# A depthwise convolution folded into the weights of the up-projection ahead of it, in the last layer of a fused decoder

**Trace summary.** How to read it: one execution, slowest core, us unless ns; L and a number is a source line. 1 busy time by engine, 2 the same in 40 slices (tenths; PEclk the granted TensorE clock), 3 DMA queues, 4 the chain that set the end, 5 groups by cost and what they waited for, 6 DMA issues and landing times.

```text
span 1152.2 us, 24800 instructions
## 1 busy us (share of the span) xinstructions
PE 896.8 (78%) x8714; PEld 731.1 (63%) x8714; DVE 594.9 (52%) x1736; ACT 540.3 (47%) x967; POOL 198.3 (17%) x228
## 2 busy tenths in 40 slices
PE   3399999674299999799889999647999999863443
PEld 2266666333299889798889899535776667641222
DVE  4345665465431414141313225337777778767887
ACT  1423323230176667476757667523444444445542
POOL 7111100000304232222222222220101111000000
PEclk9999999886599999899989999779999999985555
DMA  5633120085113232222223222332233332000000
GB/s 146 150 92 93 53 51 1 10 275 150 55 56 94 67 99 63 82 61 84 82 64 90 73 76 85 113 87 54 76 93 93 93 92 79 8 1 0 9 10 19
DMA packets 106122, 85.82 MB, mean 74 GB/s; under 512 B 10512, under 2 KB 96272, under 8 KB 106000
## 3 DMA queue, kind: packets, MB, share of 16 engines
q1 hardware_dynamic: 101584, 74.71, 22.8%
q0 software_dynamic: 4416, 9.45, 2.8%
HBM read 53.28 MB, written 29.80 MB: 72 GB/s over the span
## 4 chain that ended last, share of the span: by engine, by line
PE 47%; DVE 20%; POOL 9%; DMA 8%; issue 8%; ACT 6%; SPq 1%; ACTq 0%; POOLq 0%; DVEq 0%
PE bank L1323 7%; PE bank L1313 7%; POOL slots_x L1137 4%; POOL scratch_b L1145 3%; PE bank L529 3%; PE bank L454 3%; DVE nmax L613 3%; PE bank L439 3%; PE bank L466 3%; PE bank L463 3%; DVE x_all L595 2%; PE bank L431 2%; DMA rest<-slots_x 2%; PE bank L435 2%; PE bank L459 2%
## 5 line engine op out<-in xcount | busy, mean ns | idle before, releaser
L1313 PE MATMUL bank<-qkp 128*128 128x128 f32 x1472 | 201.0, 280 | 8.2 <-ACT qkp L1339 3.4
L1323 PE MATMUL bank<-big,qkp 128*128 x1472 | 199.4, 279 | 6.7 <-ACT qkp L1345 5.9
L544 ACT ACTIVATE scratch_e<-bank,score_scale 128x1024 f32<-128x1024 f32 x96 | 107.0, 1115 | 205.5 <-PE bank L466 205.5
L1313 PEld LDWEIGHTS bank<-qkp 128*128 128x128 f32 x1472 | 183.4, 196 | 12.3 <-issue 6.8
L1323 PEld LDWEIGHTS bank<-big,qkp 128*128 128x128 f32 x1472 | 181.6, 194 | 9.8 <-issue 9.5
L1362 DVE COPY qkp<-bank 128x128 f32<-128x128 f32 x184 | 53.4, 290 | 239.4 <-PE bank L1304 201.2
L613 DVE TENSOR_REDUCE nmax<-bank 128x8 f32<-128x1024 f32 x96 | 117.4, 1223 | 100.1 <-PE bank L439 99.5
L1339 ACT COPY qkp<-big 128x512 f32 x184 | 113.7, 618 | 89.0 <-issue 63.7
L1345 ACT ACTIVATE qkp<-bank 128x512 f32<-128x512 f32 x184 | 109.2, 593 | 38.6 <-PE bank L1313 30.1
L463 PE MATMUL bank<-big 128*128 128x128 bf16 x768 | 106.9, 220 | 0.0
L466 PE MATMUL bank<-mt_sb,m_rows 128*128 128x128 bf16 x768 | 106.9, 220 | 0.0
(11 more groups left out here) (252 smaller groups left out, 1388.4 us busy)
## 6 DMA issues: line engine op xcount, KB each, us to landing
rest<-slots_x SPq DMA_DIRECT2D x40, 256.0 KB
big<-parts_q SPq DMA_DIRECT2D x72, 128.0 KB
big<-parts_k SPq DMA_DIRECT2D x72, 128.0 KB
slots_y<-scratch_b SPq DMA_DIRECT2D x20, 256.0 KB
slots_y<-chunks SPq DMA_DIRECT2D x20, 256.0 KB
parts_q<-qkp SPq DMA_DIRECT2D x12, 384.0 KB, 2.5
parts_k<-qkp SPq DMA_DIRECT2D x12, 384.0 KB, 2.6
big<-in_L_ffn_W SPq DMA_DIRECT2D x1, 4096.0 KB, 21.5
```

The source lines that it names most:

```text
L544: act.activation(probs[g % 2][:, 1024 * half:1024 * half + 1024], bank[1][:, :], ACT.Exp, scale=score_scale[:, s:s + 1]).then_inc(exp_done, 1)
L1313: mm = pe.matmul(pb(2 + j % 2)[:, P * c:P * c + P], w1_block[j % 2][:, P * c:P * c + P], xsT_sb[j % 2], start=True, stop=True, skip_group_ ...
L1323: mm = pe.matmul(pb(6 + j % 2)[:, 0:D], hT_sb[j % 2][:, P * c:P * c + P], w2_sb[:, bass.ds(e + P * c, D)], start=(c == 0), stop=(c == FC - 1))
```

**Starting point.**

| what | value |
| --- | --- |
| time, median of 3 runs | 1155.71 us (1153.63 to 1157.63) |
| time of the profiled execution | 1153.98 us, span 1152.2 us |
| TensorE matmul busy (PE) | 896.8 us, 78% |
| VectorE busy (DVE) | 594.9 us, 52% |
| ScalarE busy (ACT) | 540.3 us, 47% |
| TensorE clock granted, last four of 40 slices of the span | 5 tenths in each |

**Reference program.**

```python
def act_quant(x):
    scale = 127.0 / jnp.clip(jnp.max(jnp.abs(x), axis=-1, keepdims=True), 1e-05)
    return jnp.clip(jnp.round(x * scale), -128, 127) / scale
def weight_quant(w):
    scale = 1.0 / jnp.clip(jnp.mean(jnp.abs(w)), 1e-05)
    return jnp.clip(jnp.round(w * scale), -1, 1) / scale
def bit_linear(x, w):
    xq = x + jax.lax.stop_gradient(act_quant(x) - x)
    wq = w + jax.lax.stop_gradient(weight_quant(w) - w)
    return jnp.einsum('bsd,hd->bsh', xq, wq)
...
h = bit_linear(x, w1)
h = depthwise_conv1d(h.transpose(0, 2, 1), conv_w, conv_b)   # 3 taps along the tokens, padded by 1
h = h.transpose(0, 2, 1)
h = jax.nn.silu(h)
return bit_linear(h, w2)
...
x = _layernorm(x + _L1_ffn_ref(x, L1_ffn_w1, L1_ffn_conv_w, L1_ffn_conv_b, L1_ffn_w2), axis=-1)
```

**Modification.** The three taps are multiplied into the ternary weights once, in steps 14 to 16 of the first attention: ScalarE makes diagonals of the taps, TensorE spreads them over the partitions, VectorE multiplies; three F32 matrices are kept. In the last feed-forward part TensorE turns the rounded activations by an F32 matmul with a diagonal of their scales, ScalarE copies the result into a tile with a zero column on either side of each sequence, and for each block three F32 matmuls over shifted windows of that tile add up in PSUM. ScalarE reads SiLU with the bias from PSUM. VectorE has no part in the convolution.

```diff
...
         w0 = sb("w0", [P, 4, D])
         row_bias = sb("row_bias", [P, 3, D])
-        f1t = sb("f1t", [P, FF], BF16)
+        w1taps = sb("w1taps", [P, 3, FF])
         f2t = sb("f2t", [P, FC, D], BF16)
...
                 pe.wait_ge(build_free, nbuild(NCH, "x"))
                 pe.matmul(pb(6)[:, 0:2], ones[:, :], wsc[:, 0:2], start=True, stop=True).then_inc(abs_total, 1)
+            if step in TAP_STEPS:
+
+                j = step - TAP_STEPS[0]
+                pe.wait_ge(f1_made, 1)
+                pe.wait_ge(taps_diag, j + 1)
+                if j:
+                    pe.wait_ge(taps_made, j)
+                for k in range(FC):
+                    mm = pe.matmul(pb(6)[:, P * k:P * k + P], ones[:, :], tap_diag[j % 2][:, P * k:P * k + P],
+                                   start=True, stop=True, skip_group_check=True)
+                mm.then_inc(taps_rows, 1)
+
+        def ternary_act(act, step):
+
+            if step + 1 in TAP_STEPS:
+                j = step + 1 - TAP_STEPS[0]
+                if j == 0:
+                    act.wait_ge(late_loaded, 16 * LATE)
+                if j >= 2:
+                    act.wait_ge(taps_rows, j - 1)
+                for k in range(FC):
+                    ins = act.activation(tap_diag[j % 2][:, P * k:P * k + P], ident[:, :], ACT.Copy,
+                                         scale=conv_w[:, k, j:j + 1])
+                ins.then_inc(taps_diag, 1)
         def prep_dve(dve, link):
...
             link(dve.reciprocal(score_scale[:, 0:1], score_scale[:, 0:1]))
         TERNARY_STEP = 3 * CB
+        TAP_STEPS = range(TERNARY_STEP + 2, TERNARY_STEP + 5)
+        tap_diag = [chunks[:, 7, :], chunks[:, 6, :]]
         def ternary_dve(dve, link, step):
...
             if step in (TERNARY_STEP + 1, TERNARY_STEP + 2):
                 n = step - TERNARY_STEP - 1
-                f, t = ((f1nat, f1t[:, :]), (f2nat, f2t[:, :, :].rearrange("p c d -> p (c d)")))[n]
+                f, t = ((f1nat, f1nat), (f2nat, f2t[:, :, :].rearrange("p c d -> p (c d)")))[n]
                 link(dve.tensor_scalar(f, f, wsc[:, 4 + n:5 + n], MAGIC, ALU.mult, ALU.add))
                 link(dve.tensor_scalar(f, f, MAGIC, 1.0, ALU.subtract, ALU.min))
-                link(dve.tensor_scalar(t, f, -1.0, None, ALU.max))
+                if n:
+                    link(dve.tensor_scalar(t, f, -1.0, None, ALU.max))
+                else:
+                    dve.tensor_scalar(t, f, -1.0, None, ALU.max).then_inc(f1_made, 1)
+            if step in TAP_STEPS:
+                j = step - TAP_STEPS[0]
+                dve.wait_ge(f1_made, 1)
+                dve.wait_ge(taps_rows, j + 1)
+                dve.tensor_tensor(w1taps[:, j, :], f1nat, pb(6), ALU.mult).then_inc(taps_made, 1)
...
-        hp = [scratch_b[:, 528 * c:528 * c + 520].rearrange("p (b t) -> p b t", b=CB) for c in range(FC)]
-        xq_f, diag = chunks[:, 6, :], chunks[:, 7, :]
-        inv_rows = scratch_b[:, 3136:3648]
-        hc = [scratch_b[:, 3648 + 512 * n:4160 + 512 * n] for n in range(2)]
+        xpad = [scratch_b[:, 528 * n:528 * n + 520].rearrange("p (b t) -> p b t", b=CB) for n in range(2)]
+        xq_f, diag, xq_r = chunks[:, 6, :], chunks[:, 7, :], chunks[:, 5, :]
         q_f = [scratch_b[:, 4672 + 512 * n:5184 + 512 * n] for n in range(2)]
         magic_t = scratch_b[:, 5700:5701]
         hs = [big[:, 2048 * n:2048 * n + 2048].rearrange("p (c t) -> p c t", c=FC) for n in range(2)]
-        xq_b, xqT_b = (chunks[:, 5, 256 * k:256 * k + 256].bitcast(BF16) for k in range(2))
         hq_b = [scratch_e[:, 2560 + 256 * n:2816 + 256 * n].bitcast(BF16) for n in range(2)]
...
                 n, j = k // CB, k % CB
                 b = 4 + j % 2
-                pe.wait_ge(silu_made, FC * n + FC)
+                if j == 0:
+                    pe.wait_ge(b_free[2], fb(2, n, 1) + 1)
+                    pe.wait_ge(b_free[3], fb(3, n, 1) + 1)
                 pe.wait_ge(b_free[b], fb(b, n, j // 2))
...
             def up_first(n):
                 pe.wait_ge(xq_made, n + 1)
+                pe.wait_ge(diag_made, n + 1)
                 pe.wait_ge(b_free[0], fb(0, n))
                 for j in range(CB):
-                    mm = pe.transpose(pb(0).bitcast(BF16)[:, P * j:P * j + P], xq_b[:, P * j:P * j + P], ident_b[:, :])
+                    mm = pe.matmul(pb(0)[:, P * j:P * j + P], xq_r[:, P * j:P * j + P], diag[:, P * j:P * j + P],
+                                   start=True, stop=True, skip_group_check=True)
                 mm.then_inc(b_ready[0], 1)
-
-                pe.wait_ge(diag_made, n + 1)
-                pe.wait_ge(b_free[1], fb(1, n))
-                pe.matmul(pb(1), ones[:, :], diag, start=True, stop=True).then_inc(b_ready[1], 1)
                 pe.wait_ge(b_free[0], fb(0, n) + 1)
             def up(n, c):
+
                 b = 2 + c % 2
                 pe.wait_ge(b_free[b], fb(b, n, c // 2))
-                pe.matmul(pb(b), f1t[:, P * c:P * c + P], xqT_b, start=True, stop=True).then_inc(b_ready[b], 1)
+                for j in range(3):
+                    mm = pe.matmul(four(pb(b)), w1taps[:, j, P * c:P * c + P], xpad[n % 2][:, :, j:j + P],
+                                   start=(j == 0), stop=(j == 2))
+                mm.then_inc(b_ready[b], 1)
             for k in steps:
...
             ins.then_inc(xq_scaled, 1)
             if n:
-                act.wait_ge(b_ready[1], fb(1, n))
+                act.wait_ge(b_ready[0], fb(0, n))
             for j in range(CB):
...
                 if n < NCH and c == 0:
                     act.wait_ge(b_ready[0], fb(0, n) + 1)
-                    act.copy(xqT_b, pb(0).bitcast(BF16)[:, 0:512]).then_inc(b_free[0], 1)
-                    act.wait_ge(b_ready[1], fb(1, n) + 1)
-                    for b in (2, 3):
-                        act.wait_ge(b_free[b], fb(b, n))
-                    act.copy(inv_rows, pb(1)).then_inc(b_free[1], 1)
+                    act.copy(xpad[n % 2][:, :, 1:P + 1], four(pb(0))).then_inc(b_free[0], 1)
                 if 0 <= k < NSEQ:
                     scaled(k)
                 if 0 <= k - 1 < NSEQ:
                     turned(k - 1)
                 if n < NCH:
-                    act.wait_ge(b_free[2 + c % 2], fb(2 + c % 2, n, c // 2) + 1)
-                    if FC * n + c >= 2:
-                        act.wait_ge(silu_made, FC * n + c - 1)
-                    act.activation(four(hc[c % 2]), hp[c][:, :, 0:P], ACT.Identity, bias=conv_b[:, c:c + 1],
-                                   scale=conv_w[:, c, 0:1]).then_inc(tap_made, 1)
-                if 0 <= k + CB < NSEQ:
-                    n1, c1 = (k + CB) // CB, (k + CB) % CB
-                    act.wait_ge(conv_made, FC * n1 + c1 + 1)
-                    act.activation(hs[n1 % 2][:, c1, :], hc[c1 % 2], ACT.Silu).then_inc(silu_made, 1)
+                    b = 2 + c % 2
+                    act.wait_ge(b_ready[b], fb(b, n, c // 2) + 1)
+                    act.activation(hs[n % 2][:, c, :], pb(b), ACT.Silu, bias=conv_b[:, c:c + 1]).then_inc(b_free[b], 1)
                 if c == CB - 2 and n + 1 < NCH:
...
             if n:
                 dve.wait_ge(b_ready[0], fb(0, n))
-            dve.tensor_scalar(xq_b, xq_f, MAGIC, 127.0, ALU.subtract, ALU.min).then_inc(xq_made, 1)
+            dve.tensor_scalar(xq_r, xq_f, MAGIC, 127.0, ALU.subtract, ALU.min).then_inc(xq_made, 1)
         def ffn_dve(dve, link, steps):
...
                     dve.tensor_scalar(q[:, 0:1], q[:, 3:4], 127.0, None, ALU.mult).then_inc(qscale_made, 1)
                     link(dve.tensor_scalar(q[:, 1:2], q[:, 2:3], 1.0 / 127.0, wsc[:, 3:4], ALU.mult, ALU.mult))
-                if n < NCH:
-                    b = 2 + c % 2
-                    if c == 0:
-                        dve.wait_ge(b_free[1], fb(1, n) + 1)
-                    dve.wait_ge(b_ready[b], fb(b, n, c // 2) + 1)
-                    dve.tensor_tensor(hp[c][:, :, 1:P + 1], four(pb(b)), four(inv_rows), ALU.mult).then_inc(b_free[b], 1)
-                if 0 <= k + CB < NSEQ:
-
-                    n1, c1 = (k + CB) // CB, (k + CB) % CB
-                    t = four(hc[c1 % 2])
-                    dve.wait_ge(tap_made, FC * n1 + c1 + 1)
-                    link(dve.scalar_tensor_tensor(t, hp[c1][:, :, 1:P + 1], conv_w[:, c1, 1:2], t, ALU.mult, ALU.add))
-                    dve.scalar_tensor_tensor(t, hp[c1][:, :, 2:P + 2], conv_w[:, c1, 2:3], t, ALU.mult,
-                                             ALU.add).then_inc(conv_made, 1)
                 if 0 <= k - 2 < NSEQ:
...
         def _(act):
             prep_act(act)
-            attn_act(act, 0, NCH)
+            attn_act(act, 0, NCH, lambda step: ternary_act(act, step))
             xattn_act(act, lambda *parts: [route_act(act, 0, part) for part in parts])
...
                 if step == CLEAR_AT:
                     dve.wait_ge(st_ready, 2 * (2 * NSEQ + 1))
-                    link(dve.memset(scratch_b[:, 0:2112], 0.0))
```

(8 more changed lines are left out.)

**Outcome.** The edit saved 1.6% of the run time.

The changed kernel takes 1136.61 us (median of 4, 1133.97 to 1139.74) against 1154.67 us for the one before (now the median of 4, 1153.30 to 1157.63): a ratio of 0.9837, 95% interval 0.9816 to 0.9859. It is faster by 18.1 us. The profiled execution has a span of 1132.2 us, 20.0 us less than before.

The account below looks back on a forecast made before the run. VectorE was taken to set the last feed-forward part's pace, passing to TensorE, whose clock decides. Sum: 1155.7 - 13 (twelve steps) - 2 (start) + 4 (matrices), about 1144 us, range 1130 to 1162.

Parts of the forecast that it names:

- the twelve steps: Last feed-forward part, first turn of hidden features to that of the last chunk: 5.0 us a step, 60 us, gaining 13.
- the four terms below: Twelve steps gain 13 us, start gains about 2, matrices add 4, the 27.5 us behind the steps stay.
- The pace passes to TensorE: Last feed-forward part: TensorE replaces VectorE as pace-setter, a step about 4.0 us at full clock, 7.8 at half.
- The clock was to stay high: TensorE's granted clock expected high for most of the twelve steps, with waits where VectorE normalises a chunk.
- the start: Start of the last feed-forward part: gains about 2 us, since blocks beside the attention's end cost TensorE more.
- Making the three matrices: In the first attention: making the three tap matrices adds an estimated 4 us.
- The 27.6 us behind the twelve steps: From the last chunk's first turn to the end: this time, given as 27.5 us, stays.
- The warning of the other side: Clock stays at half: twelve steps of 7.8 us take 94 us, kernel near 1178 us; slower given 0.19.

**Why the prediction was right in its cause and small in its size.**

The main cause of the 18.1 us is that VectorE, which set the pace of the last feed-forward part, lost its three passes a block. In the twelve steps between TensorE's first turn of hidden features back to tokens and that of the last chunk VectorE's busy time fell from 61.53 to 36.59 us, and the steps from 72.86 to 57.15 us. Three passes of the same size put back into the changed kernel, on data that nobody waits for, gave 1156.87 us, beside 1154.00 us for the kernel before: the whole gain was lost, at a granted clock of 0.90 in the twelve steps. The other way about, taking the two multiply-adds out of the kernel before gave 1141.93 us, 12 us of gain without a change to TensorE's work, at a granted clock of 0.59.

Point by point:

- The forecast was 1144 us, a gain of nearly 12 (its terms add up to 11), with VectorE's release against more F32 work on TensorE. Direction and mechanism held; the gain was 18.1 us, and three of the four terms below made it too small.
- The twelve steps were put at 5.0 us each, 60 us. They took 57.15, 4.76 us each. TensorE's three matmuls of a block took 2.6 to 2.9 us at full clock, near the forecast of 2.7; behind two normalisations, at the lower clock, they took 3.9 and 5.0.
- "The pace passes to TensorE" was half right. With the two outer taps left out the changed kernel took 1123.35 us, so they cost 13 us; VectorE's wait for the turned features fell from 16.6 to 8.3 us. Yet VectorE's passes, put back, cost 20 us. Neither engine hides behind the other: TensorE is busy 46.06 of 57.15 us, VectorE 36.59, and at two of VectorE's normalisations of a chunk TensorE stood idle for 4.6 and 4.1 us.
- The clock was to stay high with waits at the normalisations. It averaged 0.91 over the twelve steps, against 0.50 before. The Trainium skill, page "TensorE: Matmul & The Clock Gate", Part 1, puts it that "the default state is throttled, and activity releases the throttle". This trace agrees, with matmuls busy 31.92 of 72.86 us at 0.50 before and 46.06 of 57.15 us at 0.91 after. What the higher clock alone is worth was not settled: with two F32 filler matmuls a step, ahead of the block or at the step's end, the kernel before had a clock of 0.78 or 0.80 in the twelve steps, but took 1180.18 or 1169.52 us, as the fillers stood on the chain of waits themselves.
- The steps that missed most are the start, and close behind it the twelve steps (15.7 us gained, 13 forecast). The start was to gain about 2 us, because blocks beside the attention's end cost TensorE more. From the attention's last scores to the first turn it took 34.5 us after 39.7, a gain of 5.2. The chains of waits show why (start, us, what), before and then after:

```profile
1040.00 0.36 DVE x_all L595
...
1040.73 0.60 DVE scratch_b L1582
1041.33 0.67 DVE scratch_b L1588
...
1042.02 0.76 DVE scratch_b L1589
...
1042.81 0.63 ACT big L1534
...
1043.73 1.25 ACT chunks L1490 x3
...
1046.27 2.01 PE bank L1455 x2
```

```profile
1040.54 0.36 DVE x_all L596
...
1041.18 0.43 DVE chunks L1579
...
1041.97 1.14 PE bank L1485 x8
...
1043.13 0.59 ACT scratch_b L1551
...
1043.77 2.84 PE bank L1495 x6
```

  In both, VectorE normalises the attention's last chunk (L595, L596) until 1040 or 1041 us. Before, the last passes of the first chunk's convolution (L1582 to L1589), SiLU (L1534) and ScalarE's rounding of the second chunk (L1490) waited behind it, and the spreading of scales (L1455) came 5.5 us later. After, TensorE (busy all the 5 us from 1035 to 1040, where it had been busy 0.61) and ScalarE had finished all that while VectorE normalised, and the turn with the scales (L1485) began 0.8 us after VectorE had begun to round the activations (L1579). With VectorE's passes put back into the changed kernel the start took 42.7 us. The prediction gave TensorE's added time there as its reason; what VectorE no longer does at that place it did not work out.
- Making the three matrices was put at 4 us and cost 2.6 where they are made. The 27.6 us behind the twelve steps were to stay and became 28.6.
- Added up, the twelve steps, the start, the end and the matrices give 15.7 + 5.2 - 1.0 - 2.6 = 17.3 us, beside the measured 18.1 (1.4 to 1.8% of 1154.67 us, 16 to 21 us, by the interval). The difference of the two profiled spans, 20.0 us, is more than that: in this execution the cross-attention began 3.1 us later than before, yet the second attention's last scores 0.2 us earlier. Most of that came from the mixture-of-experts part between them, which the change does not touch. From its first turn on TensorE to its last that part took 412.4 to 416.0 us in the three kernels of this study with the matrices and 416.2 to 420.3 in the four without; whether that is scatter, or the matrices cost less in the end than they do where they are made, one profile of each does not show.
- The warning of the other side, a clock that stays at half and 1178 us, did not come about.

**What to carry to other kernels.**

Work moved from the engine that sets the pace to one that waits can pay even when it is dearer there: in the twelve steps 35.2 us of F32 taps came to TensorE, 24.9 us went from VectorE, and 15.7 us were won. Price it at both clock levels, and then ask which engine waits for the moved work in the order of the program: here VectorE no longer reads a block, and about half of the outer taps' time ran beside other work (27.4 us of matmuls, 13.3 us of time), while of 42.7 us of F32 fillers ahead of a block that VectorE reads 26.2 us were paid. Count what the freed engine no longer delays at the seams too: where a long normalisation had blocked it, the start of the stage gained 5.2 us.

**What the runs showed of the hardware that was not expected.**

TensorE's clock fell near the end of VectorE's normalisation, during which TensorE stood idle, and the block behind paid for it. Stretches of the changed kernel around two normalisations (us, busy of PE, PEld, DVE, ACT, POOL, granted clock, DMA):

```profile
1070.00:1075.00 5.00, 0.88 (x9) 0.63 (x7) 4.27 (x23) 3.59 (x10) 0.00 (x0) 1.00 0.00 0
1075.00:1080.00 5.00, 4.55 (x12) 2.24 (x13) 2.99 (x11) 1.25 (x2) 0.00 (x0) 0.66 0.17 52
...
1092.00:1097.74 5.74, 1.64 (x14) 1.24 (x13) 5.01 (x24) 0.69 (x1) 0.00 (x0) 0.82 0.01 3
1097.74:1102.78 5.04, 5.04 (x8) 1.98 (x9) 1.64 (x7) 1.25 (x2) 0.00 (x0) 0.53 0.18 51
```

At the first, the granted clock was still 1.00 while TensorE stood nearly idle; in the next stretch, busy again, it was 0.66, and the block at 1076.06 took 3.94 us instead of 2.63. At the second it had fallen before TensorE took up work: the stretch up to the block averaged 0.82, the microsecond from 1096 on, with TensorE idle, 0.50, the block itself 0.53, and it took 5.04 us. The two blocks together cost 3.7 us.
